# Gate and up products on rounded part and rest, another order at both ends of the attention, on eight cores

## The chip, the cores and the metric

The kernel runs on one Trainium2 chip, on all 8 of its NeuronCores at once. Each core handles one sequence of the batch (512 tokens of 128 features) and shares nothing with the others; weights are given to every core. The metric is the device time of the slowest core in microseconds. One program is launched once.

## The reference

The reference is one "macaron" block: half a feed-forward, attention, half a feed-forward, each on a layer-normed input and each added to the residual stream x. Cut to what matters:

```python
def ffn(x):                       # int32 weights of -127..127, scale 1/127
    h = silu(x @ w_gate.T / 127) * (x @ w_up.T / 127)      # 128 -> 384
    return h @ w_down.T / 127                              # 384 -> 128
def attention(x):                 # 16 heads of 64, causal
    xn = layernorm(x) * gamma + beta
    q, k, v = split(xn @ w_qkv.T)
    p = softmax(causal(q @ k.T / 8))
    return (p @ v) @ w_out.T + b_out
x = x + 0.5 * ffn(layernorm(x))
x = x + attention(x)              # norms its input itself
x = x + 0.5 * ffn(layernorm(x))
```

## The kernel before

One core holds its 512 tokens as four tiles of 128 (tokens on partitions) in `xres`, treated as two chunks of 256 tokens. All data is fp32 in SBUF; every engine's order of work is written out by hand, and semaphores join them. There is no planner: what stands earlier in an engine's block runs earlier, and a wait holds everything that stands behind it on that engine.

First feed-forward (chunks 0 and 1, called m = 0 and 1). VectorE norms a chunk (`norm`, then POOL's power in `factors`, then `normed` writes `xn`). TensorE turns `xn` (`ffn_input`, L587), ScalarE copies the turned input to SBUF (`input_copy`, L294), TensorE makes three gate products (`gates`, L615) and three up products (`ups`, L622), each 128 x 256 in fp32. An fp32 product is two matmul instructions, so three products show as x6. ScalarE takes silu (L299), VectorE multiplies (`hidden`, L453), TensorE makes the down products (`down`, L631). The residual is added on TensorE: `residual` (L600) multiplies `xres` with an identity into the bank of the down products. ScalarE later copies the sum back to `xres` (`copy_sum`, L322). ScalarE then loads the table of Exp (L287).

Attention works in 8 pairs of heads, each of 3 steps (`tiles_of`: query tiles 0 and 1, 3, 2; the last pair has 3, 2, then 0 and 1). Queries, keys and values of the first pair are made early in plain fp32 (`early_products` L663, `early_values` L666, all but the first after the scores); later ones are split products in fp32r (`split_product`, L581 to L583): rounded part times rest, rest times rounded part, rounded times rounded, at 512 columns. The split of the attention's input (`attn_split`, L479 and L481) is VectorE's. A step is `scores` (TensorE, L688), `maxima` (VectorE, L492), `exponentials` (ScalarE, L336), `recips` (VectorE, L498), `normalise` (POOL, L268), `transpose_probs` (TensorE, L699), `copy_probs` (ScalarE L343 for the first half of the columns, VectorE L503 for the second), `step_values` (TensorE, L739). Per pair, `copy_output` (ScalarE, L352), `pair_outputs` (TensorE, L759) and `add_output` (VectorE, L518) follow. The loop over n runs in this order on TensorE: turned probabilities of pair n, scores of pair n+1, values of pair n, keys n+2, outputs n, queries n+2, values of the second group (n < 4).

The last pair stands outside the loop. TensorE puts the residual and the bias into two half banks (`residual(1, c)`, L600 and L602), makes the outputs of pair 6 and 7 on top of them, and VectorE norms that sum in place (L423 for the statistics, L444 for `xn`). The last step to be finished is 23 (query tiles 0 and 1), and its copies of probabilities are queued on VectorE ahead of the norm of the other chunk. ScalarE copies the last output (L356), loads the table of Silu (L287, 1.28 us) and goes on with the second feed-forward, a = chunk 1 first and b = chunk 0 second. VectorE adds the down products to `xres` (L576) and SyncE stores each chunk. `warm` (L592) issues bf16 products of zeros that nobody reads.

## Time and profile before

| | |
|---|---|
| median of 3 runs | 120.17 us (120.17 to 120.29) |
| the profiled execution, its own time | 120.14 us |
| its span on the slowest core (core 7) | 118.3 us |
| spans of all cores | 117.5 to 118.3 us |
| TensorE / VectorE / ScalarE / POOL busy | 109.3 / 74.3 / 71.4 / 46.2 us |
| share of the chain that ended last | TensorE 78%, VectorE 9%, ScalarE 8%, POOL 2% |

The span counts from the first to the last instruction of a core; the time of the execution is 1.84 us longer. A line number in a row is the line of the kernel before. In the chain of work that ended last, a row is a piece of the path: its start, its length, the engine and what it wrote. In the groups by line, the mean is the duration of one instruction; instructions of a pipelined engine overlap, so their pitch is shorter than the mean.

### The profile page before, as it was taken

Reading aid. Unit: us, or ns where it says so; the run is one execution under the profiler, and the core shown is the slowest. Engines: PE = TensorE matmul, PEld = TensorE weight load, DVE = VectorE, ACT = ScalarE, POOL = GpSimd, SP = SyncE. Lnnn points to the kernel's source line nnn. Section 1 sums busy time; section 2 is a strip of 40 time slices with the busy share of each in tenths; the row PEclk is TensorE's granted clock in tenths of the full one; section 3 lists DMA queues with packets and bytes.
Section 4 is the critical chain, followed back from the end, with each engine's and each line's share of the span. In section 5 each row is a group of like instructions: output and inputs, shape, how many; then the busy total and the mean of one; then the engine's idle time right before and its main releaser. Section 6 shows DMA issues by size and latency. Waiting matters only on the chain.

```text
span 118.3 us, 2714 instructions; the slowest of 8 cores (117.5 to 118.3 us)
## 1 busy us (share of the span) xinstructions
PE 109.3 (92%) x1016; PEld 78.8 (67%) x1016; DVE 74.3 (63%) x257; ACT 71.4 (60%) x206; POOL 46.2 (39%) x87
## 2 busy tenths in 40 slices
PE   5999994778989999999999999999999999899991
PEld 1378963444367686866868778688687789557890
DVE  0644266469279669659759957967967924452351
ACT  5114192288769686936965966696786783462330
POOL 3256022007950970760494192085084085012000
PEclk9999999999999999999999999999999999999999
DMA  3799800000000000000000000000000000000002
GB/s 98 172 238 212 321 0 0 0 3 6 0 3 0 0 6 0 3 6 0 0 6 0 0 0 6 3 0 0 6 3 0 6 0 0 0 6 0 0 0 89
DMA packets 2317, 3.52 MB, mean 30 GB/s; under 512 B 384, under 2 KB 1408, under 8 KB 2304
## 3 DMA queue, kind: packets, MB, share of 16 engines
q1 hardware_dynamic: 2304, 3.34, 10.3%
q8 instruction: 8, 0.13, 0.4%
q14 instruction: 5, 0.04, 0.1%
...
## 4 chain that ended last, share of the span: by engine, by line
PE 78%; DVE 9%; ACT 8%; POOL 2%; issue 1%; DVEq 0%; POOLq 0%
PE bank L739 14%; PE bank L688 14%; PE bank L699 9%; PE bank L759 6%; PE bank L615 5%; PE bank L592 5%; ACT prob L336 5%; PE bank L581 5%; PE bank L631 4%; PE bank L666 3%; PE bank L622 3%; PE bank L583 3%; PE bank L582 3%; DVE xn L444 2%; PE bank L587 2%; PE bank L600 2%
## 5 line engine op out<-in xcount | busy, mean ns | idle before, releaser
L268 POOL TENSOR_SCALAR prob<-prob,rrec 128x128 f32<-128x128 f32 (+2 forms) x64 | 32.7, 532 | 41.3 <-DVE rrec L498 41.3
L336 ACT ACTIVATE prob<-bank,negm 128x128 f32<-128x128 f32 (+2 forms) x64 | 32.9, 531 | 8.5 <-DVE negm L492 8.5
L492 DVE CUSTOM_DVE_ANT_0 bank<-bank,mask 128x128 f32<-128x128 f32 (+2 forms) x64 | 29.4, 523 | 2.3 <-PE bank L688 2.0
L688 PE MATMUL bank<-k,q 64*128 64x128 f32 (+3 forms) x128 | 19.7, 442 | 2.5 <-DVE k L485 2.1
L739 PEld LDWEIGHTS bank<-pt,v 128*64 128x64 f32 x288 | 16.2, 137 | 5.0 <-issue 3.6
L739 PE MATMUL bank<-pt,v 128*64 128x128 f32 (+1 forms) x288 | 19.4, 288 | 0.1
L688 PEld LDWEIGHTS bank<-k,q 64*128 64x128 f32 x128 | 11.1, 186 | 7.4 <-issue 5.5
L503 DVE COPY pt<-bank 128x384 f32<-128x384 f32 (+1 forms) x24 | 13.1, 596 | 4.7 <-PE bank L699 4.7
L343 ACT ACTIVATE pt<-bank 128x384 f32<-128x384 f32 (+1 forms) x24 | 11.6, 525 | 3.9 <-PE bank L699 3.7
L336 ACT ACTIVATION_READ_ACCUMULATOR prob<-bank,negm 128x1 f32 x64 | 13.4, 209 | 0.0
L699 PEld LDWEIGHTS bank<-ident,prob 64*128 64x128 f32 x320 | 10.7, 139 | 3.2 <-POOL prob L268 2.6
L699 PE MATMUL bank<-ident,prob 64*128 64x64 f32 x320 | 12.0, 226 | 0.0
L233 POOL TENSOR_TENSOR rstd<-vareps,minus_half 128x2 f32<-128x2 f32 x6 | 4.2, 696 | 17.0 <-DVE vareps L434 17.0
L299 ACT ACTIVATE h_f<-bank 128x256 f32<-128x256 f32 x12 | 4.5, 384 | 9.9 <-PE bank L622 9.7
L592 PE MATMUL bank<-zero_bf 128*128 128x512 bf16 x26 | 9.1, 491 | 1.3 <-POOL zero_bf L225 1.3
L759 PE MATMUL bank<-wo,o 128*128 128x128 f32 x64 | 9.5, 286 | 0.5 <-ACT o L356 0.5
L759 PEld LDWEIGHTS bank<-wo,o 128*128 128x128 f32 x64 | 8.0, 191 | 2.4 <-ACT o L352 1.2
L453 DVE SCALAR_TENSOR_TENSOR h_f<-h_f,bank 128x256 f32<-128x256 f32 x12 | 4.9, 419 | 7.2 <-ACT h_f L299 7.1
L492 DVE DVE_READ_ACCUMULATOR2_ANT negm<- 128x1 f32 x64 | 9.2, 144 | 0.0
L498 DVE RECIPROCAL rrec<-rsum 128x2 f32<-128x2 f32 (+1 forms) x24 | 4.1, 169 | 4.9 <-ACT prob L336 4.1
L631 PE MATMUL bank<-wffn,h_f 128*128 128x128 f32 x48 | 6.9, 283 | 0.1
L581 PE MATMUL bank<-xa_lo,wqk_hi 128*128 128x512 f32 x14 | 6.9, 491 | 0.0
...
## 6 DMA issues: line engine op xcount, KB each, us to landing
...
vec<-vectors SPq DMA_DIRECT2D x1, 1.0 KB, 4.2
```

The costliest lines, as they stand in the source:

```text
L268: last = pool.tensor_scalar(cols, cols, stat(rrec, s, i, h), 1.0, ALU.mult, ALU.mult)
L336: last = act.activation(prob[h][:, s % SLOTS, cols], b_s[s % SLOTS][h][:, cols], ACT.Exp, bias=stat(negm, s, i, h), scale=-1.0, accum_out= ...
L343: act.activation(pt[:, s % SLOTS, 0:blocks, 0:DH], b_s[s % SLOTS][0][:, 0:blocks * DH].rearrange("p (b q) -> p b q", q=DH), ACT.Copy).then ...
L492: last = dve.tensor_tensor_reduce(tile, tile, mask[:, SEQ - P * (q + 1):], scale=-1.0, scalar=-MASKED, op0=ALU.add, op1=ALU.min, accum_out ...
L503: dve.tensor_copy(pt[:, s % SLOTS, 0:blocks, DH:], b_s[s % SLOTS][1][:, 0:blocks * DH].rearrange("p (b q) -> p b q", q=DH)).then_inc(pt_re ...
L581: pe.matmul(dst, lhs[0], rhs[1], start=start, stop=False)
L592: pe.matmul(into[:, :], zero_bf[:, 0:P], zero_bf[:, :], start=True, stop=True)
L631: last = pe.matmul(b_down[f][c][:, t * P:(t + 1) * P], h_f[:, i, t * P:(t + 1) * P], ffn_w(2, j), start=f == 1 and (j, t) == (0, 0), stop= ...
L688: last = pe.matmul(b_s[s % SLOTS][h][:, block_cols(s, i)], q_sb[n % 2][half(h), q * P:(q + 1) * P], k_sb[n % 2][half(h), 0:(q + 1) * P], s ...
L699: last = pe.transpose(b_s[s % SLOTS][part][:, at:at + DH], prob[h][rows, s % SLOTS, b * P:(b + 1) * P], ident[rows, rows])
L739: last = pe.matmul(into[half(h), dst], v_sb[:, g, kt, head * DH:(head + 1) * DH], turned.rearrange("p b q -> p (b q)"), start=start and kt ...
L759: last = pe.matmul(into[:, t * P:(t + 1) * P], o_sb[n % 2][:, q * P:(q + 1) * P], wo[:, n, :], start=start and t == 0, stop=stop and t == ...
```

## The change

1. Gates and ups of both feed-forwards: the turned input is kept as a rounded part `xT_hi` (ScalarE) and a rest `xT_lo` (VectorE subtracts the rounded part from the bank), the weights, whole numbers up to 127, as fp32r. Each product is two fp32r matmuls, `gate_up_hi` and `gate_up_lo`, in place of one fp32 product of two instructions. The down weights stay fp32 in a tile of their own.
2. First feed-forward: the residual products and the copies back are gone; VectorE adds the scaled down products to `xres` in SBUF (`ffn_add`) and norms from SBUF. In the second feed-forward the sum is added in the same way.
3. First pair of heads: three of the four value products come ahead of scores 1; the split of the attention's input is on POOL for chunk 0 and on VectorE for chunk 1; VectorE copies keys 0 ahead of `normed(b)`. POOL adds the output bias to `xres` once, in place of two products per chunk.
4. Last pair: one residual product per chunk; the outputs of pair 6 come after the values of steps 21 and 22 (chunk 1) and after those of step 23 (chunk 0); ScalarE copies the output of pair 6 after the exponentials of step 23 and its copy of step 21; VectorE norms chunk 1 ahead of its copy of step 23. The `warm(8)` ahead of the second feed-forward is gone.
5. Second feed-forward: chunk a's copy of the sum and of the turned input are both behind `normed` and the table load; chunk b's come between silu 1 and silu 2 of chunk a; two of b's three gate and up groups are issued ahead of the third. Its turned inputs are in bank 5.

The diff, cut to its core:

```diff
-b_in = [[bank[6][:, 0:CT], bank[7][:, 0:CT]], [bank[7][:, CT:], bank[6][:, CT:]]]
-b_sum = [[bank[6][:, CT:], bank[7][:, CT:]], [bank[7][:, 0:CT], bank[6][:, 0:CT]]]
-b_down = [b_sum[0], b_in[1]]
+b_in = [[bank[6][:, 0:CT], bank[7][:, 0:CT]], [bank[5][:, CT:], bank[5][:, 0:CT]]]
+b_down = [[bank[6][:, CT:], bank[7][:, CT:]], [bank[6][:, CT:], bank[7][:, CT:]]]
+b_sum = [bank[6][:, 0:CT], bank[7][:, 0:CT]]
...
-    pool.tensor_copy(wffn[:, 2 * HID:], wffn_i[:, 2 * HID:]).then_inc(down_weights_ready, 1)
+    pool.tensor_copy(wdown[:, :], wffn_i[:, 2 * HID:]).then_inc(down_weights_ready, 1)
...
-    pool.wait_ge(xa_lo_ready, CHUNKS)
+    pool.wait_ge(normed_ready, 2 * CHUNKS)
+    pool.wait_ge(xa_ready, 1)
+    pool.tensor_copy(chunk(xa_hi, 0), chunk(xa_f, 0)).then_inc(first_xa_hi_ready, 1)
+    pool.wait_ge(first_xa_hi_ready, 1)
+    pool.tensor_tensor(chunk(xa_lo, 0), chunk(xa_f, 0), chunk(xa_hi, 0).bitcast(FP32), ALU.subtract).then_inc(first_xa_lo_ready, 1)
...
+    pool.wait_ge(bias_loaded, 16)
+    for c in range(CHUNKS):
+        pool.tensor_tensor(chunk(xres, c), chunk(xres, c), bout[:, :], ALU.add).then_inc(bias_added, 1)
...
+    def copy_sum(m):
+
+        act.wait_ge(normed_ready, CHUNKS + m + 1)
+        act.activation(chunk(xres, chunk_of(m)), b_sum[chunk_of(m)], ACT.Copy).then_inc(sum_copied, 1)
...
-    copy_sum(0, 0)
     early_queries(0)
+    early_v(0, b_o)
     attn_input(1)
     exponentials(0, 0)
     early_queries(1)
-    copy_sum(0, 1)
     exponentials(0, 1)
-    early_v(0, b_o)
+    early_v(2, b_o)
     exponentials(1, 0)
     exponentials(1, 1)
     act.wait_ge(early_q_done, 3)
     act.activation(q_sb[1][:, :], b_x[:, :], ACT.Copy, scale=SM_SCALE).then_inc(early_q_ready, 1)
     exponentials(2, 0)
     exponentials(2, 1)
-    early_v(1, b_x)
+    early_v(3, b_x)
     qk_weights_hi(1)
-    early_v(3, b_x)
     act.wait_ge(v_loaded[1], 16)
...
         exponentials(3 * n + 3, 1)
         exponentials(3 * n + 4, 0)
         exponentials(3 * n + 4, 1)
-        copy_output(n)
+        if n < LAST - 1:
+            copy_output(n)
         exponentials(3 * n + 5, 0)
         exponentials(3 * n + 5, 1)
         if n + 2 < PAIRS:
         if n in (0, 2):
             qk_weights_hi({0: 2, 2: 3}[n])
...
     copy_probs(3 * LAST)
+    copy_output(LAST - 1)
     copy_probs(3 * LAST + 1)
     copy_last_output(1)
     copy_probs(3 * LAST + 2)
     copy_last_output(0)
     load_table(ACT.Silu)
     a, b = CHUNKS, CHUNKS + 1
-
-    act.wait_ge(stats_ready, 2 * CHUNKS + 1)
-    copy_sum(1, 1)
-    act.wait_ge(stats_ready, 2 * CHUNKS + 2)
-    copy_sum(1, 0)
-    input_copy(a)
+    copy_sum(a)
+    input_hi(a)
     silu(a, 0)
-    input_copy(b)
     silu(a, 1)
+    copy_sum(b)
+    input_hi(b)
     silu(a, 2)
     for j in range(HJ):
         silu(b, j)
...
-                                 ALU.mult, ALU.mult).then_inc(hidden_ready, 1)
+        dve.tensor_tensor(h_f[:, i, :], h_f[:, i, :], b_gu[f][i][:, CT:], ALU.mult).then_inc(hidden_ready, 1)
+
+    def input_lo(m):
+        f, c = m // CHUNKS, chunk_of(m)
+        dve.wait_ge(xT_hi_ready, m + 1)
+        dve.tensor_tensor(xT_lo[:, c, :], b_in[f][c], xT_hi[:, c, :].bitcast(FP32), ALU.subtract).then_inc(xT_lo_ready, 1)
+
+    def ffn_add(m):
+        f, c = m // CHUNKS, chunk_of(m)
+        dve.wait_ge(down_done, m + 1)
+        dve.scalar_tensor_tensor(chunk(xres, c), b_down[f][c], FFN_SCALE, chunk(xres, c),
+                                 ALU.mult, ALU.add).then_inc(ffn_added, 1)
     dve.wait_ge(x_loaded[0], 16)
     norm(0, FFN_EPS)
...
     dve.tensor_copy(wffn[:, HID:2 * HID], wffn_i[:, HID:2 * HID]).then_inc(up_weights_ready, 1)
+    input_lo(0)
     normed(1)
-    for j in range(HJ):
-        hidden(0, j)
+    hidden(0, 0)
+    hidden(0, 1)
+    input_lo(1)
+    hidden(0, 2)
     a, b = CHUNKS, CHUNKS + 1
-    dve.wait_ge(sum_done, 1)
+    ffn_add(0)
+    dve.wait_ge(ffn_added, 1)
     norm(a, ATTN_EPS)
     hidden(1, 0)
     hidden(1, 1)
     normed(a)
     hidden(1, 2)
-    dve.wait_ge(sum_done, 2)
+    ffn_add(1)
+    dve.wait_ge(ffn_added, 2)
     norm(b, ATTN_EPS)
-    normed(b)
-
-    def attn_split(c):
...
-        dve.tensor_tensor(chunk(xa_lo, c), chunk(xa_f, c), chunk(xa_hi, c).bitcast(FP32), ALU.subtract).then_inc(xa_lo_ready, 1)
+
+    def second_split():
+        dve.wait_ge(xa_ready, 2)
+        dve.tensor_copy(chunk(xa_hi, 1), chunk(xa_f, 1)).then_inc(xa_hi_ready, 1)
...
+            dve.wait_ge(bias_added, CHUNKS)
         dve.wait_ge(out_done, n + 1)
         dve.tensor_tensor(xres[:, :], b_o[:, :], xres[:, :], ALU.add).then_inc(out_added, 1)
     early_keys(0)
+    normed(b)
     dve.wait_ge(mask_ready, 2)
     maxima(0, 0)
     maxima(0, 1)
+    dve.wait_ge(early_v_done, 2)
+    dve.tensor_copy(v_sb[:, 0, 1, :], b_x[:, :]).then_inc(early_v_ready[1], 1)
     early_keys(1)
-    attn_split(0)
-    attn_split(1)
+    second_split()
     recips(0)
     maxima(1, 0)
...
-    dve.wait_ge(early_v_done, 3)
-    dve.tensor_copy(v_sb[:, 0, 2, :], b_o[:, :]).then_inc(early_v_ready[1], 1)
     for n in range(LAST):
         for s in range(3 * n, 3 * n + 3):
             copy_probs(s)
...
+    copy_probs(3 * LAST)
+    copy_probs(3 * LAST + 1)
     na, nb = 2 * CHUNKS, 2 * CHUNKS + 1
     dve.wait_ge(out_done, LAST)
     norm(na, FFN_EPS)
+    copy_probs(3 * LAST + 2)
+    normed(na)
     dve.wait_ge(out_done, LAST + 1)
     stats(nb)
-    dve.wait_ge(second_sum_copied, 1)
-    normed(na)
+    a, b = CHUNKS, CHUNKS + 1
+    input_lo(a)
     moments(nb)
     variances(nb, FFN_EPS)
-    dve.wait_ge(second_sum_copied, 2)
+    hidden(a, 0)
     normed(nb)
-    a, b = CHUNKS, CHUNKS + 1
+    hidden(a, 1)
+    hidden(a, 2)
+    input_lo(b)
+    for j in range(HJ):
+        hidden(b, j)
+    dve.wait_ge(sum_copied, CHUNKS)
     for m in (a, b):
-        for j in range(HJ):
-            hidden(m, j)
-    for m in (a, b):
-        c = chunk_of(m)
-        dve.wait_ge(sum_done, m + 1)
-        dve.tensor_tensor(chunk(xres, c), b_down[1][c], chunk(xres, c), ALU.add).then_inc(out_ready, 1)
+        ffn_add(m)
 @block.tensor
...
-            pe.matmul(b_sum[f][c], ident[:, :], bout[:, :], start=False, stop=False)
-
-    def ffn_w(part, j):
-        cols = slice((part * HJ + j) * P, (part * HJ + j + 1) * P)
-        return wffn[:, cols]
-
-    def gates(m, *js):
+    def residual(c):
+        pe.matmul(b_sum[c], ident[:, :], chunk(xres, c), start=True, stop=False)
+
+    def gate_up_hi(m, part, *js):
         f, c = m // CHUNKS, chunk_of(m)
+        if part == 0:
+            pe.wait_ge(xT_hi_ready, m + 1)
+        if m == 0:
+            pe.wait_ge((gate_weights_ready, up_weights_ready)[part], 1)
         for j in js:
-            if j == 0:
-                pe.wait_ge(xT_ready, m + 1)
-                if m == 0:
-                    pe.wait_ge(gate_weights_ready, 1)
-            pe.matmul(b_gu[f][c * HJ + j][:, 0:CT], ffn_w(0, j), xT[:, c, :], start=True, stop=False)
-
-    def ups(m, *js):
+            w = slice((part * HJ + j) * P, (part * HJ + j + 1) * P)
+            pe.matmul(b_gu[f][c * HJ + j][:, part * CT:(part + 1) * CT], wffn[:, w], xT_hi[:, c, :], start=part == 0, stop=False)
+
+    def gate_up_lo(m, *js):
         f, c = m // CHUNKS, chunk_of(m)
-        if m == 0:
-            pe.wait_ge(up_weights_ready, 1)
+        pe.wait_ge(xT_lo_ready, m + 1)
         for j in js:
-            pe.matmul(b_gu[f][c * HJ + j][:, CT:], ffn_w(1, j), xT[:, c, :], start=False, stop=True).then_inc(gate_up_done, 1)
+            for part in range(2):
+                w = slice((part * HJ + j) * P, (part * HJ + j + 1) * P)
+                last = pe.matmul(b_gu[f][c * HJ + j][:, part * CT:(part + 1) * CT], wffn[:, w], xT_lo[:, c, :],
+                                 start=False, stop=part == 1)
+            last.then_inc(gate_up_done, 1)
     def down(m, j):
         f, c = m // CHUNKS, chunk_of(m)
...
     warm(11, b_x)
     pe.wait_ge(ident_ready, 2)
     ffn_input(0)
     warm(2, b_x)
...
+    gate_up_hi(0, 0, 0, 1, 2)
+    gate_up_hi(0, 1, 0, 1, 2)
+    gate_up_lo(0, 0, 1, 2)
     ffn_input(1)
     down(0, 0)
-    gates(1, 0, 1, 2)
-    residual(0, 1)
     down(0, 1)
+    gate_up_hi(1, 0, 0, 1, 2)
+    gate_up_hi(1, 1, 0, 1, 2)
     down(0, 2)
-    ups(1, 0, 1, 2)
+    gate_up_lo(1, 0, 1, 2)
     down(1, 0)
     down(1, 1)
         if n == 0:
             pe.wait_ge(early_v_ready[0], 3)
...
     attn_input(0)
     down(1, 2)
-    warm(2, bank[3])
+    warm(1, bank[3])
     early_products(0)
-    warm(1, bank[3])
+    pe.wait_ge(v_loaded[0], 16)
+    early_values(0, b_o).then_inc(early_v_done, 1)
     scores(0)
-    pe.wait_ge(v_loaded[0], 16)
-    pe.wait_ge(first_sum_copied, 1)
-    early_values(0, b_o).then_inc(early_v_done, 1)
     attn_input(1)
+    early_values(1, b_x).then_inc(early_v_done, 1)
     early_products(1)
+    pe.wait_ge(early_v_ready[0], 1)
+    early_values(2, b_o).then_inc(early_v_done, 1)
     scores(1)
     scores(2)
-    pe.wait_ge(xa_lo_ready, CHUNKS)
-    pe.wait_ge(first_sum_copied, 2)
+    pe.wait_ge(first_xa_lo_ready, 1)
+    pe.wait_ge(xa_lo_ready, 1)
+    pe.wait_ge(early_v_ready[1], 1)
     project(1, 0, b_x).then_inc(early_q_done, 1)
-    pe.wait_ge(early_v_ready[0], 1)
+    pe.wait_ge(early_v_ready[0], 2)
     project(1, 1, b_o).then_inc(early_k_done, 1)
     pe.wait_ge(early_q_ready, 3)
-    early_values(1, b_x).then_inc(early_v_done, 1)
-    pe.wait_ge(early_k_ready, 3)
-    early_values(2, b_o).then_inc(early_v_done, 1)
-    pe.wait_ge(early_v_ready[0], 2)
     early_values(3, b_x).then_inc(early_v_done, 1)
...
-    pe.wait_ge(bias_loaded, 16)
     pe.wait_ge(out_added, LAST - 1)
-    residual(1, 0)
-    pe.wait_ge(o_ready, LAST)
-    residual(1, 1)
-    outputs(LAST - 1, 1, b_sum[1][1])
+    residual(1)
     transpose_probs(3 * LAST)
     transpose_probs(3 * LAST + 1)
-    outputs(LAST - 1, 0, b_sum[1][0])
     step_values(3 * LAST, b_last[1][:, P:], True, False)
     step_values(3 * LAST + 1, b_last[1][:, 0:P], False, True).then_inc(pv_done, 1)
+    pe.wait_ge(o_ready, LAST)
+    outputs(LAST - 1, 1, b_sum[1])
+    pe.wait_ge(o_ready, LAST + 1)
+    outputs(LAST, 1, b_sum[1], stop=True).then_inc(out_done, 1)
     transpose_probs(3 * LAST + 2)
-    pe.wait_ge(o_ready, LAST + 1)
-    outputs(LAST, 1, b_sum[1][1], stop=True).then_inc(out_done, 1)
+    residual(0)
     step_values(3 * LAST + 2, b_last[0], True, True).then_inc(pv_done, 1)
+    outputs(LAST - 1, 0, b_sum[0])
     pe.wait_ge(o_ready, LAST + 2)
-    outputs(LAST, 0, b_sum[1][0], stop=True).then_inc(out_done, 1)
+    outputs(LAST, 0, b_sum[0], stop=True).then_inc(out_done, 1)
     a, b = CHUNKS, CHUNKS + 1
-    warm(8, bank[3])
     ffn_input(a)
     warm(2, bank[3])
-    gates(a, 0, 1, 2)
-    ups(a, 0, 1, 2)
+    gate_up_hi(a, 0, 0, 1, 2)
+    gate_up_hi(a, 1, 0, 1, 2)
+    gate_up_lo(a, 0, 1, 2)
+    warm(2, bank[0])
+    down(a, 0)
     ffn_input(b)
-    down(a, 0)
-    gates(b, 0, 1, 2)
     down(a, 1)
-    ups(b, 0, 1, 2)
+    gate_up_hi(b, 0, 0, 1)
+    gate_up_hi(b, 1, 0, 1)
+    gate_up_lo(b, 0, 1)
+    gate_up_hi(b, 0, 2)
+    gate_up_hi(b, 1, 2)
+    gate_up_lo(b, 2)
     down(a, 2)
     for j in range(HJ):
```

## Rows read from the trace of the kernel before

**Rows 1.** The page, busy time, share of the span and instructions of each engine.
```profile
PE 109.3 (92%) x1016; PEld 78.8 (67%) x1016; DVE 74.3 (63%) x257; ACT 71.4 (60%) x206; POOL 46.2 (39%) x87
```
**Rows 2.** Chain that ended last, up to the loop: start us, us, engine, tile and line.
```profile
1.34 4.88 PE bank L592 x11
...
7.15 1.52 PE bank L615 x6
...
16.59 0.44 PE bank L587 x2
...
20.66 0.93 PE bank L688 x8
...
22.64 0.23 PE bank L587 x2
...
29.20 2.94 PE bank L666 x6
...
33.93 0.94 PE bank L688 x8
```
**Rows 3.** The same chain in the loop over pairs, and where the loop ends.
```profile
42.49 1.40 PE bank L699 x40
...
49.02 0.23 PE bank L582
...
52.27 1.40 PE bank L699 x40
...
95.30 0.63 PE bank L600 x2
```
**Rows 4.** The same chain, last pair and second feed-forward.
```profile
103.18 0.38 ACT o L356
...
103.58 1.28 ACT L287
...
106.61 0.43 PE bank L592 x2
...
107.08 1.56 PE bank L615 x6
...
113.94 1.80 PE bank L631 x16
...
115.76 0.43 DVE xres L576
```
**Rows 5.** Groups by line and shape, 0 to 33 us: count, busy us, mean ns, idle.
```profile
L233 POOL TENSOR_TENSOR rstd<-vareps,minus_half 128x2 f32<-128x2 f32 x4 | 2.8, 697 | 10.6 <-DVE vareps L434 10.6
L453 DVE SCALAR_TENSOR_TENSOR h_f<-h_f,bank 128x256 f32<-128x256 f32 x6 | 2.5, 418 | 2.9 <-ACT h_f L299 2.9
...
L299 ACT ACTIVATE h_f<-bank 128x256 f32<-128x256 f32 x6 | 2.3, 383 | 5.8 <-PE bank L622 5.7
...
L423 DVE BATCH_NORM_STATS2 bnst<-bank 128x6 f32<-128x128 f32 x4 | 1.0, 290 | 3.1 <-PE bank L631 3.1
...
L378 ACT ACTIVATE wv_hi<-wv 128x512 fp32r<-128x512 f32 x1 | 0.6, 624 | 0.0
```
**Rows 6.** Busy time by stretch: stretch, length, engines' busy us (instructions), granted clock, DMA share.
```profile
14.00:17.50 3.50, 3.35 (x21) 2.51 (x21) 2.69 (x10) 2.93 (x6) 0.69 (x1) 1.00 0.08 30
17.50:21.00 3.50, 1.98 (x15) 1.25 (x14) 1.97 (x8) 0.85 (x3) 0.69 (x1) 1.00 0.00 0
```
**Rows 7.** Instructions in order of time: start us, us, engine, what; POOL and VectorE.
```profile
31.68 1.27 POOL L241 TENSOR_TENSOR wqk_lo<-wqk,wqk_hi 128x512 fp32r<-128x512 f32 x1
...
94.89 1.36 POOL L268 TENSOR_SCALAR prob<-prob,rrec 128x512 f32<-128x512 f32 x2 [4.72 <-DVE rrec L498]
```
**Rows 8.** The same view, last pair.
```profile
97.86 1.62 POOL L268 TENSOR_SCALAR prob<-prob,rrec 128x128 f32<-128x128 f32 x4 [0.49 <-DVE rrec L498]
...
101.57 0.56 DVE L503 COPY pt<-bank 128x384 f32<-128x384 f32 x1 [2.06 <-PE bank L699]
102.24 0.50 DVE L423 BATCH_NORM_STATS2 bnst<-bank 128x6 f32<-128x128 f32 x2
```

More of the change, by code:

```diff
@@ L70, in build_program @@
         wffn_i = sb("wffn_i", [P, WJ * P], I32)
-        wffn = sb("wffn", [P, WJ * P])
+        wffn = sb("wffn", [P, 2 * HID], FP32R)
+        wdown = sb("wdown", [P, HID])
         xres = sb("xres", [P, QT * P])
@@ L83, in build_program @@
         xn = sb("xn", [P, NORMS, CT])
-        xT = sb("xT", [P, CHUNKS, CT])
+        xT_hi = sb("xT_hi", [P, CHUNKS, CT], FP32R)
+        xT_lo = sb("xT_lo", [P, CHUNKS, CT], FP32R)
         h_f = sb("h_f", [P, CHUNKS * HJ, CT])
@@ L217, in _ @@
             for m in (CHUNKS, CHUNKS + 1):
-                sp.wait_ge(out_ready, m - CHUNKS + 1)
+                sp.wait_ge(ffn_added, m + 1)
                 sp.dma_start(chunk(out_d, chunk_of(m)), chunk(xres, chunk_of(m))).then_inc(stored, 16)
@@ L290, in _, with input_hi @@
             load_table(ACT.Silu)
-            def input_copy(m):
+            def input_hi(m):
                 act.wait_ge(xT_done, m + 1)
-                act.activation(xT[:, chunk_of(m), :], b_in[m // CHUNKS][chunk_of(m)], ACT.Copy).then_inc(xT_ready, 1)
+                act.activation(xT_hi[:, chunk_of(m), :], b_in[m // CHUNKS][chunk_of(m)], ACT.Copy).then_inc(xT_hi_ready, 1)
             def silu(m, j):
@@ L307, in _ @@
             act.activation(wffn[:, 0:HID], wffn_i[:, 0:HID], ACT.Copy).then_inc(gate_weights_ready, 1)
-            input_copy(0)
+            input_hi(0)
             silu(0, 0)
             silu(0, 1)
-            input_copy(1)
+            input_hi(1)
             silu(0, 2)
@@ L319, in attn_input @@
                 act.activation(chunk(xa_f, c), b_a[c], ACT.Identity, bias=beta, scale=gamma).then_inc(xa_ready, 1)
-            def copy_sum(f, c):
-                act.activation(chunk(xres, c), b_sum[f][c], ACT.Copy).then_inc((first_sum_copied, second_sum_copied)[f], 1)
+            def copy_sum(m):
+                act.wait_ge(normed_ready, CHUNKS + m + 1)
+                act.activation(chunk(xres, chunk_of(m)), b_sum[chunk_of(m)], ACT.Copy).then_inc(sum_copied, 1)
             def early_v(kt, bank_v):
@@ L418, in normed_tile @@
                 c = norm_chunk(i)
-                return (chunk(xres, c), b_sum[0][c], b_sum[1][c])[i // CHUNKS][:, t * P:(t + 1) * P]
+                return (b_sum[c] if i >= 2 * CHUNKS else chunk(xres, c))[:, t * P:(t + 1) * P]
             def stats(i):
@@ L472, in _ @@
             hidden(1, 2)
-            dve.wait_ge(sum_done, 2)
+            ffn_add(1)
+            dve.wait_ge(ffn_added, 2)
             norm(b, ATTN_EPS)
-            normed(b)
-            def attn_split(c):
-                dve.wait_ge(xa_ready, c + 1)
-                dve.tensor_copy(chunk(xa_hi, c), chunk(xa_f, c)).then_inc(xa_hi_ready, 1)
-                dve.wait_ge(xa_hi_ready, c + 1)
-                dve.tensor_tensor(chunk(xa_lo, c), chunk(xa_f, c), chunk(xa_hi, c).bitcast(FP32), ALU.subtract).then_inc(xa_lo_ready, 1)
+            def second_split():
+                dve.wait_ge(xa_ready, 2)
+                dve.tensor_copy(chunk(xa_hi, 1), chunk(xa_f, 1)).then_inc(xa_hi_ready, 1)
+                dve.wait_ge(xa_hi_ready, 1)
+                dve.tensor_tensor(chunk(xa_lo, 1), chunk(xa_f, 1), chunk(xa_hi, 1).bitcast(FP32), ALU.subtract).then_inc(xa_lo_ready, 1)
             def early_keys(c):
@@ L515, in add_output @@
                 if n == 0:
-                    dve.wait_ge(first_sum_copied, CHUNKS)
+                    dve.wait_ge(bias_added, CHUNKS)
                 dve.wait_ge(out_done, n + 1)
@@ L555, in _ @@
                     copy_values(n)
-            for s in range(3 * LAST, STEPS):
-                copy_probs(s)
+            copy_probs(3 * LAST)
+            copy_probs(3 * LAST + 1)
             na, nb = 2 * CHUNKS, 2 * CHUNKS + 1
@@ L631, in down @@
                     last = pe.matmul(b_down[f][c][:, t * P:(t + 1) * P], h_f[:, i, t * P:(t + 1) * P],
-                                     ffn_w(2, j), start=f == 1 and (j, t) == (0, 0), stop=(j, t) == (HJ - 1, TC - 1))
+                                     wdown[:, j * P:(j + 1) * P], start=(j, t) == (0, 0), stop=(j, t) == (HJ - 1, TC - 1))
                 if j == HJ - 1:
-                    last.then_inc(sum_done, 1)
+                    last.then_inc(down_done, 1)
             pe.wait_ge(constants_ready, 2)
@@ L640, in _ @@
             warm(2, b_x)
-            gates(0, 0, 1, 2)
-            residual(0, 0)
-            ups(0, 0, 1, 2)
+            gate_up_hi(0, 0, 0, 1, 2)
+            gate_up_hi(0, 1, 0, 1, 2)
+            gate_up_lo(0, 0, 1, 2)
             ffn_input(1)
             down(0, 0)
-            gates(1, 0, 1, 2)
-            residual(0, 1)
             down(0, 1)
+            gate_up_hi(1, 0, 0, 1, 2)
+            gate_up_hi(1, 1, 0, 1, 2)
             down(0, 2)
-            ups(1, 0, 1, 2)
+            gate_up_lo(1, 0, 1, 2)
             down(1, 0)
@@ L746, in pair_values @@
                     pe.wait_ge(early_v_ready[1], 1)
+                    pe.wait_ge(early_k_ready, 3)
                 elif n <= VROUNDS:
```

10 lines of the change are left out of this document (3 added, 7 removed).

## Prediction, made before the change was run

> **What bounds the kernel now.** I read the busy shares first: TensorE is busy 109.3 of 118.3 us [rows 1], so the path can be expected to run through it. The chain that ended last then tells where. From 42.49 to 95.30 us it is TensorE without a gap, one pair every 9.78 us [rows 3]. Nothing there is touched, so this middle can only be moved as a whole. The two ends differ. Up to 33.93 us the chain hops between TensorE and the norm, split and copy steps of the others [rows 2]; in the stretch 17.50 to 21.00 TensorE is busy 1.98 of 3.50 us [rows 6]. After 95.30 the chain passes the last copy of an output, the table load and the two chunks of feed-forward [rows 4]. The reader is to ask at each end which wait ends last, and by how much "start of scores 3" (33.93) and "loop end to last add" (95.30 to 115.76) shrink.
>
> **Prices.** An fp32 product of 256 columns costs 2 x 0.215 = 0.43 us on TensorE (six instructions of ups in 1.29 us; L615's 1.52 holds the drain too) [rows 2]. An fp32r product of 256 columns isn't in the trace. Nearest rows: fp32r at 512 columns has a pitch of 0.23 us [rows 3], half of it is 0.117; an fp32 pass of 128 columns with a weight load of its own has a pitch of 1.80/16 = 0.113 [rows 4]. Lower bound 0.107 (half of the fp32 pass of 0.215), upper bound 0.215 (no faster per instruction than that pass). I take 0.12, as the 128-column row shows that a load per 0.113 us is possible. Twelve of them cost 1.44 us per chunk in place of 2.58; at 0.215 they would cost 2.58, no gain.
>
> The Trainium skill (TensorE: Matmul & The Clock Gate, LDWEIGHTS) puts a load of 128 columns at columns/1.2 ns, 107 ns. Were it not hidden behind the stream, twelve products would by that page cost 12 x (0.117 + 0.107) = 2.7 us, a small loss; the pitch of 0.113 with a load in it [rows 4] speaks against that.
>
> The rest (VectorE's subtraction from the bank) is like L453, 0.42; silu and input copy 0.38 to 0.40; POOL's power 0.70; statistics 0.50 plus 0.25 and 0.17 behind them; a turn of two tiles 0.44 [rows 2, 5]. POOL's bias adds are halves of its 512-column subtraction of 1.27 [rows 7], 0.64 each; its split of a chunk is at most the same once for the rounding and once for the rest.
>
> **First feed-forward**, in the clock of the run before. The turned input is copied by 7.08 us; six hi products run to 7.83 while VectorE subtracts (7.09 to 7.51), so the rest costs nothing on the path; without that cover it would cost 0.42. The rest pushes normed(1) behind it (end 8.13, and POOL's down weights to 8.7); the down products need these only at 9.15, when hidden(0,0) ends. Lo products end at 8.55, silu 0 starts at 8.27 (an fp32r pair 0.24 + drain 0.2). ScalarE's order sets the next: silu 0, silu 1, input 1 at 9.09 to 9.47. Hi products of chunk 1 run 10.05 to 10.77, down(0,2) to 11.22, lo to 11.94. VectorE adds at 11.42 to 11.84 and has the variance at 12.83, hidden twice by 13.70 (POOL's power ends 13.60), norm to 14.32. The attention's first turn starts at 14.36 where the run before has 16.59 [rows 2]: **-2.2**. Of it roughly 1.4 is products, 0.86 the two residual products; the add of 0.42 gives some back.
>
> **First heads.** down(1,2) ends 15.25, the first input is copied to 15.39, queries and keys 0 and one value product follow to 17.18. VectorE adds and norms chunk 1 (variance 16.88), copies keys 0 (17.29) while POOL takes its power (16.95 to 17.65), and norms to 18.28. Scores 0 start at 17.35 instead of 20.66 and the second turn at 18.31 instead of 22.64 [rows 2]: -4.3. Values 1 (18.55) fill the wait for the input copy, products 19.41 to 20.27, values 2 to 21.13, scores 1 and 2 to 22.85, the projections of pair 1 to 24.24. A new wait of VectorE for values 1 (done 19.6) holds keys 1 and the split, but maxima end at 19.8 anyway; its copy costs 0.69 there. The last value product waits for ScalarE's query copy (25.02) and ends at 25.91; before, three products took 2.94 us at that place [rows 2]. Here the next thing is late: POOL's third normalise. ScalarE's exponentials of step 2 end at 26.15, POOL at 27.65, the third turn at 27.9; ScalarE's queue (values 3, two weight roundings at about 0.5 pitch) reaches the first copy of probabilities at 27.73 to 28.21. Scores 3 start at 28.46 against 33.93: **-5.5**. The lead of 0.86 us more that TensorE has is lost here.
>
> Behind it POOL's queue grows: weights 1.27, bias 1.28, value weights 1.27 from 27.68 end at 31.5; normalise 3 starts some 4.2 us after scores 3 in either kernel (32.7), so 1.2 us of cover are left. All loads have landed: the DMA share is 0.08 from 14.00 to 17.50 and 0.00 after [rows 6]; the first users moved are the q, k and v weights at 15.4 to 16.3, bounded by the old first uses only from above. The loop is entered 5.5 earlier and unchanged. I count -5.4.
>
> **Last pair**, again in the old clock (loop end 95.30). One residual product (0.43) instead of four and no outputs stand ahead of the turns, so the turns now wait for POOL, whose steps 21 and 22 occupy 94.89 to 97.37 (1.36 for the first) [rows 7]: turned by 97.6. ScalarE, without the output copy in its way, ends the exponentials at 96.8, then copies step 21, output 6, step 22 (98.3). Values run 97.8 to 99.5, outputs of chunk 1 to 100.4, VectorE norms it from 100.65. This gain of 1.6 us is not kept: the copy of step 23 now stands on VectorE behind this norm, 101.67 to 102.23, where it was 101.57 to 102.13 [rows 8]. The last values and ScalarE's last copy (103.18, then the load of 1.28) [rows 4] stay where they were, +0.1. The removed warm products are off the path; so is the norm of chunk a. What is gained: after the table load (105.0) come a copy (0.3) and the input copy (0.38), gates start at 105.78 instead of 107.08 [rows 4]: -1.3.
>
> **Second feed-forward.** Silu 0 starts 1.16 us after the gates (six hi 0.72, pair and drain 0.44) instead of 2.03: -0.87, so 2.17 in front. Chunk b: VectorE's norm ends 108.5, ScalarE copies the sum and then, after the turn, the input (109.35), silu 2 follows, and VectorE's rest of b waits behind hidden(a,2), 110.2 to 110.6. That wait is new and holds TensorE: hi products are done at 109.9. Lo from 110.65, the last group and down(a,2) to 112.05, then twelve down passes; the last add starts at 113.6 instead of 115.76 [rows 4]: **-2.2**. The adds and stores are as before.
>
> **Sum.** -5.4 - 2.2 = -7.6 against 120.14 us of the profiled execution (118.3 span and 1.84 around it), which is 0.03 from the median of 120.17. Some 25 handovers are priced at 0.03 us in this walk; the chain's own handovers are longer in places, and I put 0.3 for them. 120.14 - 7.6 + 0.3 = **112.8 us**.
>
> **Rivals.** (1) fp32r at 256 columns is bound by its weight load, nearer the upper bound 0.215: front and back each lose about 1.1 us, less where other waits cover: 114.5 us. For it: no row has this shape; against: pitch 0.113. Chance 0.12. (2) The front's lead is partly lost at the crossing of queues: VectorE holds split, copies and maxima in one order, ScalarE three large copies. If scores 3 waits for one more exponential pair and a normalise (1.5 + 1.1 us, of which about half is covered), 114.2 us. Chance 0.12. (3) The clock. The run before starts at the low level, 1.2 GHz: 11 bf16 products take 4.88 us [rows 2], 0.444 each, and a later one 0.215 [rows 4], the 2.4 GHz level, although the granted clock reads 1.00 in every stretch. TensorE now has less to do at both ends; a fall to 1.2 GHz from the wait at 12 us to the second turn doubles some 4 us of work on the path: 116 us. Against: 17.50 to 21.00 [rows 6] has 1.98 of 3.50 busy, and what follows is at full speed; my walk has 1.4 us as its longest wait. Chance 0.05. [...] (4) Slower than before: the same fall, but kept into the loop, where every pair is 9.78 us of TensorE work [rows 3]. It decides from 7.6 us of path work at the low level, under one pair; two pairs give 132 us. Chance 0.02. (5) The change doesn't do what it says, the ends being covered otherwise (the loop entered no earlier): 118 us, chance 0.01.
>
> **How the numbers follow.** The forecast, within 0.9 us, has 0.68. Low end: fp32r at 0.107 and handovers at nothing give 112.2, and 0.5 less if the last rest isn't late: 111.7. High end: it takes in rivals 1 and 2, 115.0. Outside lie rival 3, 4 and 5 and some misjudged waits, under 0.2. A measurement tells about 0.2% here. Faster 0.97, same 0.01, slower 0.02.
>
> **What would show it.** Pitch of the fp32r products of 0.12; attention's first turn near 14.4; second turn near 18.3; scores 3 near 28.5; VectorE's copy of step 23 behind the norm of chunk 1; gates 10.5 us after the loop's end; a TensorE wait of 0.7 us for b's rest; pair pitch 9.78 unchanged. Wrong it would be if bf16 or fp32 pitches double anywhere after 6 us, if POOL's longer queue makes the second pair's turns wait, or if the turns of the last pair don't wait for POOL.

## The result and the profile after

The changed kernel takes 114.14 us (median of three executions) against 120.17 us of the kernel before on the same chip: ratio 0.948, 95% interval 0.945 to 0.951. Some executions are slow for any kernel, with the cores of one die at a lower granted clock (122.78 us here, 125.42 in e4), and are left out of all comparisons. Timed again beside the experiments (e0 below) the changed kernel takes 113.89 us, ratio 0.946 (0.943 to 0.950). Forecast were 112.8 us, so the gain is 6.0 us of the 7.4 that were expected.

The page and the cores of the changed kernel; the first row is engine, busy us, share, instructions, the others are span and mean granted clock. The cores aren't alike: six end at 111.0 to 111.4 us, two at 112.5.

```profile
PE 101.8 (90%) x1000; PEld 73.1 (65%) x1000; DVE 75.1 (67%) x261; ACT 70.5 (63%) x204; POOL 48.7 (43%) x91
```
```profile
core 2: 111.4 us, clock 1.000
core 3: 111.0 us, clock 1.000
core 4: 112.5 us, clock 1.000
...
core 7: 112.5 us, clock 1.000
```

The chain that ended last on core 7 (start us, us, engine, tile, line; L653 is down, L611 the turn, L710 scores, L634 and L642 the hi and lo products, L471 the add):

```profile
2.09 6.30 DMA wffn_i<-w_ffn
...
8.41 0.37 DVE wffn L480
...
8.83 0.63 PE bank L634 x3
...
16.01 0.37 PE bank L611 x2
...
19.08 0.86 PE bank L710 x8
19.94 0.41 PE bank L611 x2
...
26.89 1.14 PE bank L688 x2
...
29.68 0.39 ACT pt L354
...
30.32 0.94 PE bank L710 x8
...
102.13 0.98 PE bank L634 x6
103.11 0.71 PE bank L642 x6
...
108.11 1.83 PE bank L653 x16
...
109.97 0.42 DVE xres L471
```

The same view of core 3, up to scores 3:

```profile
7.00 0.98 PE bank L634 x6
...
14.54 0.37 PE bank L611 x2
...
17.61 0.86 PE bank L710 x8
18.47 0.41 PE bank L611 x2
...
28.84 0.94 PE bank L710 x8
```

Here is the surprise. On core 7 the chain begins with a load that the chain of before did not hold [rows 2]: the up weights land at 8.4 us, and only then can VectorE round them to fp32r (L480). TensorE has done three gates and waits for the first up. On core 3 they were there, and the six hi products run in one piece from 7.00. From there on the two cores do the same, 1.5 us apart: second turn at 19.94 and 18.47, scores 3 at 30.32 and 28.84. Core 3 stands within 0.4 us of where the walk of the prediction put core 7, 18.31 and 28.46; with its span of 111.0 us and the 1.8 around it an execution would take, by estimate, the 112.8 us of the forecast.

The wait of TensorE on core 7, in order of time, and below it the same rounding in the kernel before, where VectorE waited for this load too, by 0.2 to 0.6 us on five of the eight cores, though no engine waited for that rounding (start us, us, what, idle before):

```profile
8.83 0.63 PE L634 MATMUL bank<-xT_hi,wffn 128*128 128x256 f32 x3 [1.78 <-DVE wffn L480]
```
```profile
6.40 0.36 DVE L462 CAST wffn<-wffn_i 128x384 f32<-128x384 int32 x1 [0.19 <-DMA wffn_i<-w_ffn]
```

Instructions in order of time give the end of the loop, which both kernels mark with the residual product; first before, then after (start us, us, what):

```profile
95.23 0.70 PE L600 MATMUL bank<-xres,ident 128*128 128x256 f32 x2
```
```profile
91.63 0.70 PE L624 MATMUL bank<-xres,ident 128*128 128x256 f32 x2
...
98.03 0.55 DVE L525 COPY pt<-bank 128x384 f32<-128x384 f32 x1
```

With these the difference of core 7 in the two profiles splits into stages:

| stage, core 7 | before | after | change | forecast |
|---|---|---|---|---|
| start to scores 0 | 20.66 | 19.08 | -1.6 | -3.3 |
| scores 0 to scores 3 | 13.27 | 11.24 | -2.0 | -2.2 |
| scores 3 to the loop's end | 61.30 | 61.31 | 0.0 | 0.0 |
| loop's end to the last add | 20.53 | 18.34 | -2.2 | -2.2 |
| sum | 115.76 | 109.97 | -5.8 | -7.6 (the first two counted as -5.4), with 0.3 for handovers -7.3 |

The first stage alone differs between cores: scores 0 start at 17.5 to 17.9 us on six of them, at 18.9 and 19.0 on cores 4 and 7. All other stages are the same on all cores within 0.1 us, here and in the runs below, so they can be read from any core.

### The profile page after: what moved, and what is told of

Read it like the earlier page. It is cut to its first block, busy times and chain, and to the rows that moved or that the text cites. A ratio compares the mean times of both kernels' runs of the same rounds, so it can differ in the third digit from the quotient of the medians.

```text
span 112.5 us, 2686 instructions; the slowest of 8 cores (111.0 to 112.5 us)
## 1 busy us (share of the span) xinstructions
PE 101.8 (90%) x1000; PEld 73.1 (65%) x1000; DVE 75.1 (67%) x261; ACT 70.5 (63%) x204; POOL 48.7 (43%) x91
## 3 DMA queue, kind: packets, MB, share of 16 engines
q1 hardware_dynamic: 2304, 3.34, 10.5%
## 4 chain that ended last, share of the span: by engine, by line
PE 66%; ACT 11%; DVE 9%; DMA 6%; POOL 2%; issue 2%; SPq 1%; DVEq 0%
PE bank L710 14%; PE bank L761 13%; PE bank L721 8%; DMA wffn_i<-w_ffn 6%; PE bank L782 5%; PE bank L653 5%; ACT prob L347 5%; PE bank L605 5%; DVE bank L514 4%; PE bank L688 3%; PE bank L607 3%; PE bank L606 3%; PE bank L634 2%; POOL prob L274 2%; PE bank L685 2%
## 5 line engine op out<-in xcount | busy, mean ns | idle before, releaser
L274 POOL TENSOR_SCALAR prob<-prob,rrec 128x128 f32<-128x128 f32 (+2 forms) x64 | 32.7, 532 | 34.6 <-DVE rrec L520 34.6
L710 PE MATMUL bank<-k,q 64*128 64x128 f32 (+3 forms) x128 | 19.7, 443 | 0.5 <-ACT pt L354 0.5
L761 PE MATMUL bank<-pt,v 128*64 128x128 f32 (+1 forms) x288 | 19.4, 287 | 0.5 <-DVE pt L525 0.5
L710 PEld LDWEIGHTS bank<-k,q 64*128 64x128 f32 x128 | 11.0, 186 | 6.1 <-issue 3.7
L721 PE MATMUL bank<-ident,prob 64*128 64x64 f32 x320 | 12.9, 227 | 0.4 <-POOL prob L274 0.3
L653 PE MATMUL bank<-wdown,h_f 128*128 128x128 f32 x48 | 7.0, 286 | 1.5 <-DVE h_f L461 1.5
L616 PE MATMUL bank<-zero_bf 128*128 128x512 bf16 x18 | 6.4, 495 | 1.3 <-POOL zero_bf L227 1.3
L653 PEld LDWEIGHTS bank<-wdown,h_f 128*128 128x128 f32 x48 | 5.9, 191 | 2.6 <-DVE h_f L461 1.8
L359 ACT ACTIVATE q<-bank 128x512 f32<-128x512 f32 x6 | 3.6, 598 | 5.5 <-PE bank L607 5.5
L530 DVE COPY k<-bank 128x512 f32<-128x512 f32 x6 | 4.2, 692 | 4.2 <-PE bank L607 4.2
```

The lines of the kernel that those rows point to most:

```text
L274: last = pool.tensor_scalar(cols, cols, stat(rrec, s, i, h), 1.0, ALU.mult, ALU.mult)
L616: pe.matmul(into[:, :], zero_bf[:, 0:P], zero_bf[:, :], start=True, stop=True)
L653: last = pe.matmul(b_down[f][c][:, t * P:(t + 1) * P], h_f[:, i, t * P:(t + 1) * P], wdown[:, j * P:(j + 1) * P], start=(j, t) == (0, 0), ...
L710: last = pe.matmul(b_s[s % SLOTS][h][:, block_cols(s, i)], q_sb[n % 2][half(h), q * P:(q + 1) * P], k_sb[n % 2][half(h), 0:(q + 1) * P], s ...
L721: last = pe.transpose(b_s[s % SLOTS][part][:, at:at + DH], prob[h][rows, s % SLOTS, b * P:(b + 1) * P], ident[rows, rows])
L761: last = pe.matmul(into[half(h), dst], v_sb[:, g, kt, head * DH:(head + 1) * DH], turned.rearrange("p b q -> p (b q)"), start=start and kt ...
```

## Experiments

Theory W: the missing 1.4 us are a wait for the up weights on the core where they land last. Rival Q: VectorE's and ScalarE's queues cross at the first heads, the same on every core. Ratios are to the kernel before, run beside each experiment. "Rounding" is the time at which VectorE starts to round the up weights; on the late cores it waits for their landing. "Scores 0", "middle" (scores 0 to the first add of an output) and "end" (loop's end to the last add) are read per core from the views by line; the changed kernel has 17.5 to 19.0, 18.1 and 18.35.

**e0, the changed kernel again.**

> The changed kernel unaltered, so that its edits below have a neighbour on the same chip. Theory W (the slowest core is one whose up weights land late, at 8.4 us in place of 6.2 to 7.3): between 113.3 and 114.4 us, cores 1.0 to 1.5 us apart, and the late ones are those where VectorE's rounding of the up weights starts last. Rival Q (the queues of VectorE and ScalarE cross, the same on every core): all cores within 0.5 us of each other, about 114.2.

113.89 us, spans 110.6 to 112.3, a little further apart than stated. This fits theory W: the late core is now core 3, whose weights are rounded at 8.2 us; scores 0 there at 18.8, elsewhere 16.9 to 17.9.

**e1, up weights earlier.**

```diff
 load_ffn(0)
-load_x(1)
 load_ffn(1)
+load_x(1)
```

> SyncE loads the up weights ahead of the input's second chunk. Theory W: no core's TensorE waits for them, the slowest core comes to the others, 112.9 to 113.3 us, and the spread of the cores falls under 0.7 us; the second chunk's norm starts up to 0.8 us later, of which at most 0.2 us reach the path. Rival Q: no gain, or a loss of 0.2 us or more from the later second chunk.

113.68 us, ratio 0.946 (0.944 to 0.947), not to be told from e0, and so outside theory W's 112.9 to 113.3; by the time alone rival Q has it. The spread shrank, to 0.6 us of span in the profiled execution and 0.7 to 1.1 in the others, but the rounding came no earlier on average: it now starts at 6.6 to 7.6 us, since it stands on VectorE behind the norm of the second chunk, whose input lands later. The chain of the latest core shows that (start us, us, what):

```profile
2.10 4.61 DMA xres<-x
6.72 0.50 DVE bnst L431 x2
...
7.70 0.27 DVE wffn L480
...
8.01 0.62 PE bank L634 x3
```

TensorE's wait is now for another load. The order was cured, the time was not.

**e2 and e3, up weights one transfer later, in the changed kernel and in the one before.**

```diff
 load_x(1)
-load_ffn(1)
 load_ffn(2)
+load_ffn(1)
```

> SyncE loads the up weights one transfer later, behind the down weights. Theory W: every core now waits for them, they land 1.0 to 2.0 us later, and the time rises by about as much from the slowest core's present wait: 115.0 to 116.3 us. Rival Q: within 0.3 us of the changed kernel.

> The same edit of the loads in the kernel before. There the up products start behind six gate instructions and a residual product (8.7 to 9.1 us), so theory W expects that most of the delay is covered: 120.2 to 121.2 us, a loss at least 0.8 us smaller than in the changed kernel. Rival Q: both kernels lose the same.

e2: 113.95 us (median of three executions; 0.949, 0.946 to 0.952), with a fourth, the profiled one, at 116.18; e3: 120.61 us (1.002, 1.001 to 1.003). By the ratios both kernels lose 0.2 to 0.4 us, which is less than theory W asked of e2 and what rival Q says. The rounding starts only about 1 us later than in e0, so the times alone don't separate W from Q. The stages of the single cores do. In the changed kernel, over the profiled executions whose first products ran at full clock: rounding at 6.2 to 6.9 us gives scores 0 at 16.9 to 17.9; 7.3 gives 17.9, 7.6 gives 18.2, 8.1 gives 18.7, 8.4 gives 19.0: from 7 us on one for one. In the kernel before 6.2 to 7.4 gives 19.8 to 20.7 without any order, 7.6 gives 20.7 and 8.9 gives 21.1: the 1.7 us from 7.2 on cost 0.7 to 1.0. The old order had slack there and the new one has none; this is W.

e2's profiled execution shows what a still longer wait can do. Cores 2 and 3 waited 2.13 and 1.95 us for the up weights, and the granted clock fell to 0.50 behind it; scores 0 started at 20.9 and 20.4 us, where one for one would give 19.3 and 19.4. Core 2, the wait and then its stretches (stretch, length, busy us of PE, PEld, DVE, ACT, POOL, granted clock, DMA share, GB/s):

```profile
9.16 0.62 PE L634 MATMUL bank<-xT_hi,wffn 128*128 128x256 f32 x3 [2.13 <-DVE wffn L480]
```
```profile
8.00:10.00 2.00, 0.84 (x7) 0.84 (x8) 1.20 (x4) 0.00 (x0) 0.00 (x0) 1.00 0.96 220
10.00:12.00 2.00, 1.68 (x11) 1.47 (x10) 1.45 (x4) 1.32 (x4) 1.83 (x4) 0.74 0.83 170
12.00:14.00 2.00, 2.00 (x12) 2.00 (x11) 0.00 (x0) 0.00 (x0) 1.27 (x1) 0.50 1.04 352
```

**e4, step 23 between statistics and moments.**

```diff
-norm(na, FFN_EPS)
+stats(na)
 copy_probs(3 * LAST + 2)
+moments(na)
+variances(na, FFN_EPS)
```

> VectorE copies the probabilities of step 23 between the statistics and the moments of chunk 1's last norm, in place of behind the whole norm. In the profile of the changed kernel the copy ends at 98.58 us, ScalarE's at 98.15. Theory C (this copy holds the last values): the last values start 0.35 to 0.45 us earlier after the loop's end, and the loop's end to the last add falls from 18.3 to 17.9 us; the time by 0.4. Rival T (the table load or the chunk's norm takes its place): no gain in that stretch.

End 17.95 us on every core, 0.4 less, as theory C says; time 113.14 us (median of four executions; 0.942, 0.937 to 0.948). The front varies by more than this gains, so the time alone is a weak witness; the stage is not.

**e5, plain fp32 products.**

```diff
-wffn = sb("wffn", [P, 2 * HID], FP32R)
+wffn = sb("wffn", [P, 2 * HID])
...
-xT_hi = sb("xT_hi", [P, CHUNKS, CT], FP32R)
+xT_hi = sb("xT_hi", [P, CHUNKS, CT])
...
-input_lo(0)
...
-gate_up_lo(0, 0, 1, 2)
```

All calls of `gate_up_lo` and `input_lo` go, and the last hi product ends the sum.

> Part 1 undone alone: gates and ups are plain fp32 products on the unsplit turned input, all orders and queues as in the changed kernel, no subtraction on VectorE. By the pitches (0.215 a pass, 0.118 an fp32r product) a chunk costs 2.58 in place of 1.42 us. Theory P: front and back each lose 0.9 to 1.5 us, the back a little less since the wait for the second chunk's rest is gone; 115.9 to 116.6 us. Rival H (other waits cover the products): under 0.5 us at each end, 114.6 us.

118.36 us (0.984, 0.983 to 0.986), more than theory P. The end is 19.65, 1.3 more; the middle stays 18.05. Scores 0 start at 19.6 to 20.0 on four cores, 2.0 later, and at 21.2 to 21.8 on the four others. The stretches of core 0 (stretch, length, busy us of PE, PEld, DVE, ACT, POOL, granted clock, DMA share, GB/s) and the wait ahead of its fall:

```profile
14.00:16.00 2.00, 0.29 (x3) 0.10 (x1) 1.57 (x8) 1.75 (x3) 0.16 (x1) 1.00 0.23 93
16.00:18.00 2.00, 1.86 (x12) 1.71 (x13) 1.34 (x5) 0.00 (x0) 0.53 (x1) 0.79 0.00 0
18.00:20.00 2.00, 1.78 (x7) 1.62 (x8) 1.12 (x5) 0.56 (x1) 0.00 (x0) 0.50 0.00 0
```
```profile
16.14 1.17 PE L636 MATMUL bank<-wdown,h_f 128*128 128x128 f32 x8 [1.85 <-DVE h_f L461]
```

The granted clock falls to 0.50, from the level of 2.4 GHz to that of 1.2. TensorE had stood still for 1.85 us just before. Core 1 had the same wait of 1.85 us in the same place and kept its clock. So the slowest core pays the products (3.3 us) and the fall (about 1.7) together, and part 1 of the change is worth 3.3 us where TensorE stays fast. The time rises by 4.5 us and not by 5.0; the changed kernel's slowest core has the wait for the up weights in it already. In the changed kernel the same wait is 1.13 us on core 7, and the granted clock read 1.00 throughout:

```profile
14.85 1.16 PE L653 MATMUL bank<-wdown,h_f 128*128 128x128 f32 x8 [1.13 <-DVE h_f L461]
```

**e6, values late.**

```diff
 early_products(0)
-early_values(0, b_o).then_inc(early_v_done, 1)
 scores(0)
+early_values(0, b_o).then_inc(early_v_done, 1)
 attn_input(1)
-early_values(1, b_x).then_inc(early_v_done, 1)
 early_products(1)
-early_values(2, b_o).then_inc(early_v_done, 1)
 scores(1)
 scores(2)
...
 project(1, 1, b_o).then_inc(early_k_done, 1)
+early_values(1, b_x).then_inc(early_v_done, 1)
+early_values(2, b_o).then_inc(early_v_done, 1)
 early_values(3, b_x).then_inc(early_v_done, 1)
```

The waits are left out here; the copies of the values on ScalarE and VectorE move with the products.

> The order of the first heads' value products undone alone: scores 0 ahead of values 0, values 1 to 3 in a row behind the projections of pair 1; the split of chunk 0 stays on POOL, the keys ahead of the norm. Theory V (the three products of 2.94 us stand on the path there): scores 0 start up to 0.5 us earlier but the turns of the first probabilities end 1.0 to 2.0 us later, and the time rises to 115.0 to 115.8. Rival N (POOL's third normalise and ScalarE's queue are the bound there anyway): within 0.4 us of the changed kernel.

115.1 us (0.958, 0.956 to 0.960). Scores 0 start earlier, 17.1 to 18.1, and the middle is 20.05, as in the kernel before (20.0 to 20.1): 1.95 us. Theory V; rival N, under 0.4 us, is out. ScalarE's queue is the bound only once the values are out of the way, as e8 shows.

**e7, second chunk's order.**

```diff
 silu(a, 1)
+silu(a, 2)
 copy_sum(b)
 input_hi(b)
-silu(a, 2)
```

> ScalarE takes chunk a's third silu ahead of chunk b's copies, so that VectorE's third product of a is done when b's rest can be made. In the changed kernel TensorE waits 0.53 us for b's rest behind that product (106.08 to 106.50, then the rest). Theory R: the wait goes, the loop's end to the last add falls by 0.3 to 0.5 us. Rival B (the bound is b's norm and turn): under 0.1 us, since silu only moves into time that ScalarE has free.

End 17.7 us, 0.65 less; 113.12 us (0.943, 0.940 to 0.946). Theory R, and more than it asked: VectorE's third product of chunk a was the gate of b's rest. These are the two rows of the changed kernel that stood in a line, before TensorE's lo products at 106.89:

```profile
106.08 0.42 DVE L461 TENSOR_TENSOR h_f<-h_f,bank 128x256 f32<-128x256 f32 x1 [0.90 <-ACT h_f L308]
106.42 0.42 DVE L466 TENSOR_TENSOR xT_lo<-bank,xT_hi 128x256 fp32r<-128x256 f32 x1
```

**e8, weight roundings behind the copies.**

```diff
-qk_weights_hi(1)
-act.wait_ge(v_loaded[1], 16)
-act.activation(wv_hi[:, :], wv[:, value_cols(1)], ACT.Copy).then_inc(wv_hi_ready, 1)
 for n in range(LAST):
     for s in range(3 * n, 3 * n + 3):
         copy_probs(s)
+    if n == 0:
+        qk_weights_hi(1)
+        act.wait_ge(v_loaded[1], 16)
+        act.activation(wv_hi[:, :], wv[:, value_cols(1)], ACT.Copy).then_inc(wv_hi_ready, 1)
```

> ScalarE rounds the second group's query and key weights and the value weights behind its three copies of the first pair's probabilities, not ahead of them. In the changed kernel they take 28.64 to 29.68 us and the copy follows to 30.07, while the turns end at 29.84. Theory S (ScalarE's queue sets the start of scores 3): scores 0 to the first add of the output falls from 18.1 by 0.3 to 0.5 us, no more, since the turns wait for POOL's third normalise. Rival L (the later rounding holds POOL's rest of the weights and the keys of pair 2): no gain, or a loss of up to 0.5 us.

112.82 us (0.937, 0.935 to 0.939), middle 17.45, 0.65 less. Theory S, slightly more than stated. It has the lowest time of the single edits, but by its stage it pays as much as e7; the times also differ by the landings at the front.

**e9, up weights on ScalarE's queue.**

```diff
-load_ffn(1)
+act.dma_start(wffn_i[:, HID:2 * HID], wffn_d[:, HID:2 * HID]).then_inc(ffn_loaded[1], 16)
```

> ScalarE issues the load of the up weights as its first work at about 0.7 us; SyncE issues the others. Theory W: the up weights are rounded on every core by 7.0 us, scores 0 start at 17.6 us or earlier on all cores, slowest core 111.2 us, time 112.9 to 113.2. Rival D (the transfers share the same engines, so that the input or the gate weights land later instead): those cores' first norm or gates start 0.5 us or more later, and the time stays at 113.5 to 114.

115.32 us (0.959, 0.957 to 0.960), a loss of over 1 us, more than rival D stated, but by its mechanism. The instructions in order of time show on core 4 when the first norm can start; in the kernel before it did at 2.8 to 3.4 us on all cores:

```profile
5.04 0.49 DVE L431 BATCH_NORM_STATS2 bnst<-xres 128x6 f32<-128x128 f32 x2 [5.04 <-DMA xres<-x]
```

On the eight cores it starts at 3.6 to 5.0 us: the first chunk of the input lands later now that the up weights are issued at the same time. Rounding starts at 6.9 to 8.3, no better either, since it stands behind that norm. On core 4 TensorE had then waited 2.02 us for the first normed chunk, and its granted clock reads 0.59 from 8 to 10 us; scores 0 start at 20.0 there, at 17.6 to 18.9 elsewhere.

**e10, two warm products less.**

```diff
-warm(11, b_x)
+warm(9, b_x)
```

> Nine products of zeros in place of eleven at the start. Eleven end at 6.21 us on most cores, at 0.44 each the low level of 1.2 GHz, while the first normed chunk is ready at 5.4. Theory F (this is the floor of the front on cores whose weights are on time): the first turn starts 0.6 to 0.8 us earlier there, scores 0 at 16.9; cores with late weights keep 18.8 to 19.0, so the time gains 0 to 0.5 us. Rival G (the clock rises later, with less work before it): the first gates run at 0.43 a pass in place of 0.21 somewhere and scores 0 start no earlier.

114.03 us (0.949, 0.945 to 0.952), no difference to be measured. Both mechanisms are there, on different cores. The chain of core 0, then that of core 5 (start us, us, what):

```profile
6.63 1.01 PE bank L634 x6
```
```profile
7.58 1.28 PE bank L634 x6
8.86 1.28 PE bank L642 x6
```

Core 0 starts early at the full level, 0.118 a product, scores 0 at 17.2. Core 5 pays 0.21 a product, nearly twice as much, for all twelve, scores 0 at 18.6 although its up weights were rounded at 7.4; core 7 does the same with weights rounded at 6.8. The slowest core is what counts.

**e11, the edits of e1, e4, e7 and e8 together.**

> The edits of e1, e4, e7 and e8 together: up weights loaded ahead of the second chunk, copy of step 23 between statistics and moments, third silu of chunk a ahead of b's copies, ScalarE's weight roundings behind its copies. The stages measured one by one give: scores 0 at 17.6 to 18.2 us by core, scores 0 to the first add of the output 17.45, the loop 54.5 as ever, its end to the last add 18.35 - 0.4 - 0.65 = 17.3. Sum theory: the last add of the slowest core ends 1.7 us ahead of e1's, time 112.0 us (111.7 to 112.3). Rival O (the two edits behind the loop meet the same wait, or the chip's share of late transfers differs): 112.5 us or more.

112.45 us, ratio 0.935 (0.933 to 0.937), faster than both kernels, but above the 111.7 to 112.3 of the sum theory. Middle and end are both 17.4 us on every core, so these gains add (forecast 17.45 and 17.3). The front didn't follow: in the profiled execution core 3 starts scores 0 at 20.1 us. The second chunk's input was its late transfer, and TensorE's clock was low afterwards. Core 1 of e4, rounded at 8.5 us like this one but at full clock, has scores 0 at 19.1, so the clock costs about 1.0 of it (the chain, then the stretches of that core):

```profile
2.10 5.46 DMA xres<-x
```
```profile
7.00:9.00 2.00, 0.47 (x4) 0.26 (x4) 1.35 (x7) 0.00 (x0) 0.37 (x1) 1.00 0.95 278
9.00:11.00 2.00, 2.00 (x11) 1.98 (x11) 1.19 (x5) 0.77 (x2) 1.29 (x3) 0.53 0.79 138
```

Its other executions take 112.1 to 112.6 us. Whether e8 with e4 and e7 and the loads in the old order would do better wasn't tried.

## Why the prediction was right and where it missed

- **First feed-forward: this step failed.** It let the hi products run without a break from 7.08 to 7.83 and priced no load there; it took the up weights as present, as TensorE shows no wait for them in the kernel before. That kernel asked for them some 1.7 us later (9.11 us, against 7.4 on core 3 now), behind gates and residual. The change removed the work that covered the load, so the slowest of eight cores falls 1.4 us behind the others. The cause rests on the chains, on the order of rounding and scores 0 over all cores, and on e2; no run brought the weights early to all cores and left the rest alone, as e1 and e9 delayed the input instead. The sentence on the loads spoke of the attention's weights only. No rival had this wait; what was weighed held for all cores alike, while the metric takes the worst of eight. Forecast -2.2 at the attention's first turn, measured 16.59 to 16.01 on core 7 (-0.6), 14.54 on core 3 against 14.36 forecast.
- **Products against sums there.** The walk gave about 1.4 us to the products and the rest to the residual. e5 shows 2.0 us for the products in the front: both chunks' twelve are nearly all on the path. On a core with its weights on time some 1 us of the front's gain is left (20.66 to 17.6, less 2.0) for the residual, the copies back and the orders together. No run undoes these alone, nor part 4.
- **The price of fp32r at 256 columns**, 0.12 us by estimate from bounds of 0.107 and 0.215, measured 0.71/6 = 0.118. Rival 1 is out. The Trainium skill (TensorE: Matmul & The Clock Gate, LDWEIGHTS) gives a load of 128 columns 107 ns; if it weren't hidden, a product would by estimate cost 0.22. The trace has these loads at 190 ns each in the mean, longer than the pitch itself, so they run beside the products and aren't paid one by one.
- **First heads**, -2.2 from scores 0 to scores 3, measured -2.0; ScalarE's queue was named as what is late next, and e8 confirms it with 0.65 us.
- **The loop** is unchanged, 61.3 us from scores 3 to its end in both.
- **Last pair and second feed-forward**, -2.2, measured -2.2. VectorE's copy of step 23 behind the norm was named as what eats the early gain (e4: 0.4), b's rest as the wait that holds TensorE (0.7 us forecast, 0.53 in the trace; e7: 0.65). Gates start 10.5 us after the loop's end (102.13 - 91.63), as forecast.
- **The clock.** Rival 3 didn't happen in the changed kernel. Its core 7 waited 1.78 us at 7 us and kept the clock. In its neighbours it fell, after a wait of TensorE in the front: on three to seven cores in each execution of e5, on two in the profile of e2, on one in those of e9 and e11. In e5 it costs 1.7 us per core, not 3: the margin was thinner than a chance of 0.05 says.
- **POOL's longer queue** hid as forecast: bias and value weights end at 33.2 us on core 7, the second pair's first normalise starts at 34.6, and the middle shows no loss.
